# A state-space block on eight cores: upper channels on both partition halves, and a carried scan state multiplied into the leading decay

**Trace summary.** The page is one execution under the profiler, slowest core; times in us unless marked ns, Lnnn a source line. Parts: engine busy times, 40 slices in busy tenths (PEclk is TensorE's granted clock), DMA queues, the critical chain, the costliest instruction groups (busy, mean ns, idle before and its releaser), DMA issues.

```text
span 1232.3 us, 62868 instructions; the slowest of 8 cores (1212.9 to 1232.3 us)
## 1 busy us (share of the span) xinstructions
PE 1082.4 (88%) x27556; PEld 580.2 (47%) x27556; DVE 1082.3 (88%) x1114; ACT 844.6 (69%) x1317; POOL 998.9 (81%) x586
## 2 busy tenths in 40 slices
PE   6986898999988999998999999999989997779875
PEld 3433454555544545544455555555545554422353
DVE  3693798999998999999999999999999999878668
ACT  3576776777776767676767776777767775658535
POOL 3632798999998989999999898888899999736533
PEclk7998899999999999999999999999999999989977
DMA  5015654555555555555555555555555555512001
GB/s 163 1 60 137 154 144 128 147 135 146 138 138 134 143 129 146 138 138 144 133 149 156 138 139 138 140 147 146 142 145 142 143 149 158 133 45 62 25 1 52
DMA packets 150749, 152.39 MB, mean 124 GB/s; under 512 B 72927, under 2 KB 107360, under 8 KB 150476
## 3 DMA queue, kind: packets, MB, share of 16 engines
q1 hardware_dynamic: 150476, 148.37, 45.9%
HBM read 126.79 MB, written 21.50 MB: 120 GB/s over the span
## 4 chain that ended last, share of the span: by engine, by line
PE 47%; DVE 23%; issue 16%; POOL 7%; ACT 3%; SPq 2%; DMA 1%; ACTq 0%; POOLq 0%; DVEq 0%
PE ps L1064 21%; DVE arena L1383 19%; PE ps L1074 10%; PE ps L1031 4%; PE ps L1032 4%; POOL arena L310 3%; PE ps L1144 2%; ACT arena L760 1%; DVE arena L294 1%; POOL arena L629 1%; PE ps L972 1%; PE ps L1046 1%; POOL arena L592 1%; DVE u_hi L1367 1%; SPq L399 1%
## 5 line engine op out<-in xcount | busy, mean ns | idle before, releaser
L1383 DVE TENSOR_TENSOR_SCAN arena<-arena,ps 128x512 f32<-128x512 f32 x768 | 906.7, 1251 | 81.5 <-PE ps L1064 78.0
L310 POOL TENSOR_TENSOR arena<-arena 128x1024 f32<-128x1024 f32 x383 | 755.5, 1993 | 77.5 <-DVE arena L1383 74.4
L760 ACT ACTIVATE arena<-arena,expA 128x512 f32<-128x512 f32 x768 | 484.9, 713 | 113.8 <-PE ps L1074 105.6
L1064 PE MATMUL ps<-arena 64*32 64x128 f32 x24576 | 483.7, 281 | 87.9 <-issue 58.5
L1064 PEld LDWEIGHTS ps<-arena 64*32 64x32 f32 x24576 | 368.7, 106 | 339.0 <-issue 335.6
L1074 PE MATMUL ps<-arena,gather 128*32 128x512 f32 x1536 | 266.0, 613 | 9.2 <-POOL arena L310 4.2
L724 ACT ACTIVATE arena<-ps 128x256 f32<-128x256 f32 x64 | 31.1, 488 | 85.1 <-PE ps L1046 85.0
L1074 PEld LDWEIGHTS ps<-arena,gather 128*32 128x32 f32 x1536 | 45.8, 109 | 91.5 <-issue 76.9
L1031 PE MATMUL ps<-u_lo,xw_lo 128*128 128x512 f32 x128 | 72.7, 650 | 2.8 <-issue 1.5
L555 POOL TENSOR_TENSOR arena<-arena,u_hi 128x512 f32<-128x512 f32 x32 | 41.2, 1286 | 32.6 <-ACT arena L700 32.6
L1032 PE MATMUL ps<-u_hi,xw_hi 128*128 128x512 f32 x128 | 65.7, 595 | 0.0
(11 more groups left out here) (160 smaller groups left out, 827.1 us busy)
## 6 DMA issues: line engine op xcount, KB each, us to landing
arena<-delta_rows SPq DMA_DIRECT2D x384, 128.0 KB, 3.1
arena<-b_runs SPq DMA_DIRECT2D x256, 128.0 KB, 3.1
arena<-c_rows SPq DMA_DIRECT2D x256, 128.0 KB, 3.0
delta_rows<-arena SPq DMA_DIRECT2D x32, 256.0 KB, 2.6
delta_rows<-arena SPq DMA_DIRECT2D x32, 128.0 KB, 3.8
b_runs<-arena SPq DMA_DIRECT2D x256, 4.0 KB, 1.8
b_runs<-arena SPq DMA_DIRECT2D x4, 512.0 KB, 5.4
z_rows<-arena SPq DMA_DIRECT2D x8, 256.0 KB, 2.6
```

The lines of the kernel that those rows point to most:

```text
L310: return eng.tensor_tensor(ch.weighed(s)[:, :, flip], ch.span(s)[:, :, flip], c_row[:, :, flip], ALU.mult)
L760: act.activation(ch.span(s, a), delta_rep[:, g, :], ACT.Exp, scale=expA[:, ch.k, i:i + 1]).then_inc(decay_ready, 1)
L1064: mm = pe.matmul(to, du_t[ch.par][rows, k, g * CW:(g + 1) * CW], spots[rows, j, :, :], start=True, stop=True)
L1383: dve.tensor_tensor_scan(ch.span(s, a)[:, flip], ch.span(s, a)[:, flip], driven[:, :, a][:, flip], before, ALU.mult, ALU.add).then_inc(sca ...
```

**Timings so far.**

| what | value |
|---|---|
| time, median of 3 runs | 1258.23 us (1254.5 to 1262.67) |
| span of the profiled execution, slowest core | 1232.3 us |
| spans of the 8 cores | 1212.9 to 1232.3 us |
| TensorE busy | 1082.4 us (88%) |
| VectorE busy | 1082.3 us (88%) |
| ScalarE busy | 844.6 us (69%) |
| GpSimd busy | 998.9 us (81%) |
| chain that ended last | TensorE 47%, VectorE 23%, issue 16%, GpSimd 7% |
| first scan starts, last scan ends | 118.6 us, 1087.2 us |

**Task.**

```python
x_dbl = jnp.einsum('bkdl,kcd->bkcl', xs, x_proj_weight)
dts, Bs, Cs = jnp.split(x_dbl, [DT_RANK, DT_RANK + D_STATE], axis=2)
dts = jnp.einsum('bkrl,kdr->bkdl', dts, dt_projs_weight)
delta = jax.nn.softplus(dts + dt_projs_bias[None, :, :, None])
A = -jnp.exp(A_logs).reshape(K, D_INNER, D_STATE)
...
def step(hst, inp):
    u_t, d_t, B_t, C_t = inp
    hst = hst * jnp.exp(d_t[..., None] * A) + (d_t * u_t)[..., None] * B_t[:, :, None, :]
    return (hst, jnp.einsum('bkdn,bkn->bkd', hst, C_t))
...
ys = jnp.moveaxis(yL, 0, -1) + Dk[None, :, :, None] * xs
y01 = ys[:, 0:2] + ys[:, 2:4][..., ::-1]
y = y01[:, 0][..., inv_d] + y01[:, 1][..., inv_a]
```

**Patch.** The upper 64 channels lie on both partition halves: the first 32 of each 64 positions on partitions 0 to 63, the other 32 on 64 to 127, so their tiles are 256 columns wide instead of 512. The projection gives B, C and the 6 rows of dt, which ScalarE copies and a second small matmul widens to delta; before, the product of both weights was formed once at the start. y stays in PSUM: a matmul with the identity (in the first sweep with the diagonal of the skip weights, on u) begins each chunk's sum, and ScalarE copies the sum out, where before GpSimd added it. A scan starts from the constant 1.0, and GpSimd multiplies the first decay column by the last column of the previous chunk beforehand, for two steps (four columns) at a time. ScalarE makes the decays five steps ahead instead of three, and the sums go in units of 2, 4, 2 and 4 steps.

```diff
-AHEAD = 3
-
-SAVE_AT, ADD_AT = 5, 5
-ACT_AT = {"du": 2, "copy": 7}
+AHEAD = 5
+CARRY_AHEAD, CARRY_RUN = 3, 2
+
+SAVE_AT = 5
+ACT_AT = {"du": 2, "copy": 7, "softplus": 8}
 POOL_AT = {"times_u": (9, 10)}
 
-PE_PLAN = ("turn 0", "late 0", "fill 3", "turn 1", "fill 4", "late 1", "fill 5", "fill 6", "project 0", "fill 7", "project 1",
-           "fill 8", "fill 9", "sum 0 0", "fill 10", "sum 0 1", "fill 11", "sum 1 0", "next 0", "sum 1 1", "next 1", "next 2")
+UNITS = ((0, 1), (2, 3, 4, 5), (6, 7), (8, 9, 10, 11))
+NUNIT = len(UNITS)
+PE_PLAN = ("turn 0", "late 0", "fill 3", "turn 1", "fill 4", "late 1", "fill 5", "fill 6", "project 0", "carry_y", "fill 7", "project 1",
+           "fill 8", "sum 0", "fill 9", "fill 10", "sum 1 0", "fill 11", "sum 1 1", "next 0", "sum 2", "next 1", "next 2")
...
+        def side_rows(ap, direction, q):
+            return ap[:, direction * (L // 2):(direction + 1) * (L // 2)].rearrange("p (w x) -> p x w", x=HALF)[:, bass.ds(q * ROWS, ROWS), :]
+        def of_side(v, side):
+            return v.rearrange("p (w s x) -> p s w x", s=SIDES, x=HALF)[:, side, :, :]
+        def by_row(v):
+            return v.rearrange("p (w x) -> p w x", x=HALF)
+        def half_of(n):
+            return slice(n % 2 * DHI, (n % 2 + 1) * DHI)
+        def part(v, n, z):
+            return v[n % 2][z][half_of(n), :] if z else v[n % 2][z]
+        def unit_of(step):
+            return next(i for i, unit in enumerate(UNITS) if step in unit)
...
+            def finals(self, steps):
+                return hst_all[:, steps, :, self.last:self.last + 1]
+            def heads(self, steps):
+                return hst_all[:, steps, :, self.head:self.head + 1]
...
-                    for h in range(HALVES):
-                        sp.dma_start(c_dram[ch.par][:, h * NB * TB:(h + 1) * NB * TB].rearrange("n (k t) -> n k t", t=TB),
-                                     by_block(bc_raw[ch.d0 + NS:ch.d0 + 2 * NS, :])[:, h, :, :]).then_inc(bc_stored, 16)
+                    for side in range(SIDES):
+                        at = side * XD + NS
+                        sp.dma_start(of_side(c_dram[ch.par], side), by_row(bc_raw[at:at + NS, 0:TS])).then_inc(bc_stored, 16)
...
-                    sp.dma_start(delta_dram[ch.par][DLO:DI, :], t_l[0][ch.r0:ch.r0 + DHI, :]).then_inc(delta_stored, 16)
+                    for side in range(SIDES):
+                        sp.dma_start(delta_dram[ch.par][DLO:DI, side * TS:(side + 1) * TS], t_l[0][side * DHI:(side + 1) * DHI, 0:TS]).then_inc(delta_stored, 16)
...
-                    cols = bass.ds(ch.t0, T)
-                    pool.tensor_tensor(by_block(du[v]), in_time(t_l[v]), in_time(u_lo[:, ch.dir, cols] if v else u_hi[:, cols]), ALU.mult).then_inc(du_done, 1)
-                def add_sums(ch):
-                    if ch.kk == 2:
-                        return
-                    lo, hi, u0, u1, r = y_parts(ch)
-                    pool.wait_ge(y_copied, y_count(COPIES, ch, COPIES[ch.kk] - 1))
-                    pool.tensor_tensor(lo, y_st[0], lo, ALU.add).then_inc(y_added, 1)
-                    pool.wait_ge(y_copied, y_count(COPIES, ch, COPIES[ch.kk]))
-                    pool.wait_ge(y_added, y_count(ADDS_Y, ch, 1))
-                    pool.tensor_tensor(hi, y_st[1][r, :], hi, ALU.add).then_inc(y_added, 1)
-                    pool.wait_ge(y_added, y_count(ADDS_Y, ch, 2))
+                    if v:
+                        cols = bass.ds(ch.t0, T)
+                        pool.tensor_tensor(by_block(du[1]), in_time(t_l[1]), in_time(u_lo[:, ch.dir, cols]), ALU.mult).then_inc(du_done, 1)
+                    else:
+                        pool.tensor_tensor(du[0][:, 0:TS], t_l[0][:, 0:TS], u_hi[:, bass.ds(ch.s0, TS)], ALU.mult).then_inc(du_done, 1)
                 def pre(ch, nx):
                     for early in (ch, nx):
                         for v in range(2):
                             times_u(early, v)
+                def carry(ch, s):
+                    steps = slice(s, s + CARRY_RUN)
+                    pool.wait_ge(decay_ready, ch.n(NCOL, 2 * (s + CARRY_RUN)))
+                    pool.wait_ge(scan_done, previous(ch).n(NSCAN, 2 * (s + CARRY_RUN)))
+                    pool.tensor_tensor(ch.heads(steps), ch.heads(steps), previous(ch).finals(steps), ALU.mult).then_inc(carried, 1)
                 def body(ch, nx, then, kind):
                     for s in range(NSTEP):
                         if s in POOL_WEIGHS:
                             weigh(pool, ch, s, None if nx or s + 1 < NSTEP else 0).then_inc(weighted, 1)
-                        if not ch.first and s == ADD_AT:
-                            add_sums(previous(ch))
+                        if s % CARRY_RUN == 1:
+                            if s + CARRY_AHEAD < NSTEP:
+                                if ch.c:
+                                    carry(ch, s + CARRY_AHEAD)
+                            elif nx and nx.c:
+                                carry(nx, s + CARRY_AHEAD - NSTEP)
...
-                up, down = slice(0, DHI), slice(DHI, P)
-                silu_twice(dup_hi[0], acc_hi[:, q, :], cb[:, 1:2], hi_silu)
-                silu_twice(dup_hi[1][down, :], acc_hi[up, q, :], cb[up, 1:2], hi_silu)
-                silu_twice(dup_hi[1][up, :], acc_hi[down, q, :], cb[down, 1:2], hi_silu)
+                if q >= 2:
+                    act.wait_ge(hi_placed, 4 * (q - 1))
+                silu_twice(dup_hi[q % 2], acc_hi[:, q, :], cb[:, 1:2], hi_silu)
...
                 def softplus(ch, v):
-                    act.wait_ge(pre_filled, ch.n(2, v + 1))
+                    act.wait_ge(delta_filled, ch.n(1, 1))
                     if not ch.first:
                         act.wait_ge(du_done, ch.n(2, v - 1))
-                        act.wait_ge(delta_stored, ch.n(32, 0))
-                    act.activation(t_l[v], bank(2 * ch.made_in + v), ACT.Softplus, bias=dtb[:, 1 - v, ch.k:ch.k + 1]).then_inc(delta_done, 1)
+                        act.wait_ge(delta_stored, ch.n(48, 0))
+                    bias = dtb[:, 1 - v, ch.k:ch.k + 1]
+                    if v:
+                        to = t_l[1].rearrange("p (w s x) -> p s w x", s=SIDES, x=HALF)
+                        made = ps[:, 2 * ch.made_in:2 * ch.made_in + 2, 0:TS].rearrange("p s (w x) -> p s w x", x=HALF)
+                        act.activation(to, made, ACT.Softplus, bias=bias).then_inc(delta_done, 1)
+                    else:
+                        act.activation(t_l[0][:, 0:TS], bank(2 * ch.made_in)[:, TS:T], ACT.Softplus, bias=bias).then_inc(delta_done, 1)
 
                 def copy_bc(ch):
-                    act.wait_ge(pre_filled, ch.n(2, 1))
+                    act.wait_ge(xdbl_filled, ch.n(1, 1))
                     if not ch.first:
-                        act.wait_ge(bc_stored, ch.n(16 * HALVES, 0))
+                        act.wait_ge(bc_stored, ch.n(16 * SIDES, 0))
                         act.wait_ge(b_turned, ch.n(1, 0))
-                    r = slice(ch.d0, ch.d0 + 2 * NS)
-                    act.activation(by_block(bc_raw[r, :]), in_time(bank(2 * ch.made_in)[r, :]), ACT.Copy).then_inc(bc_copied, 1)
+                        act.wait_ge(delta_filled, ch.n(1, 0))
+                    act.activation(bc_raw[:, 0:TS], bank(2 * ch.made_in + 1)[:, TS:T], ACT.Copy).then_inc(bc_copied, 1)
...
-                def copy_sums(ch):
-                    lo, hi, u0, u1, r = y_parts(ch)
-                    if ch.kk == 0:
-                        act.activation(lo, u0, ACT.Copy, scale=dsum[:, 0:1]).then_inc(y_copied, 1)
-                        act.activation(hi, u1, ACT.Copy, scale=dsum[r, 1:2]).then_inc(y_copied, 1)
-                    act.wait_ge(summed, ch.n(3, 3))
-                    if ch.kk == 2:
-                        act.activation(lo, bank(Y_BANK), ACT.Copy).then_inc(y_copied, 1)
-                        act.activation(hi, bank(Y_BANK + 1)[0:DHI, :], ACT.Copy).then_inc(y_copied, 1)
-                    else:
-                        if ch.i:
-                            act.wait_ge(y_added, y_count(ADDS_Y, ch, 0))
-                        act.activation(y_st[0], bank(Y_BANK), ACT.Copy).then_inc(y_copied, 1)
-                        act.activation(y_st[1][r, :], bank(Y_BANK + 1)[0:DHI, :], ACT.Copy).then_inc(y_copied, 1)
...
+                def copy_sums(ch):
+                    lo, hi = y_parts(ch)
+                    act.wait_ge(summed, ch.n(NUNIT, NUNIT))
+                    act.activation(lo, bank(Y_BANK), ACT.Copy).then_inc(y_copied, 1)
+                    act.activation(hi, bank(Y_BANK + 1)[:, 0:TS], ACT.Copy).then_inc(y_copied, 1)
...
-                        act.activation(ch.span(s, a), delta_rep[:, g, :], ACT.Exp,
-                                       scale=expA[:, ch.k, i:i + 1]).then_inc(decay_ready, 1)
+                        to, deltas = ch.span(s, a), delta_rep[:, g, :]
+                        if g >= NJ:
```

(177 more changed lines are left out.)

201 lines of the change are left out of this document (85 added, 116 removed).

**Predicted.** The scan loop was taken as the bound, 30.2 us a chunk with VectorE scanning for 28.3. From 1258 us, 27 came off for the loop and 6 for prologue and tail: 1225 us, range 1198 to 1252.

**After the run.** The kernel now needs 12.9% more time.

The changed kernel takes 1418.54 us (median of 4 runs, 1415.37 to 1421.64) against 1256.37 us for the kernel before on the same chip: the ratio is 1.129, with a 95% interval of 1.125 to 1.133. It is 13% slower; 1225 us had been forecast. In some executions of a kernel the cores of one die show a lower granted clock and the time is up to a few per cent longer; the ratios in this document leave these out, the medians don't.

A forecast was written before the change was run, and what follows sets the result against it.

The forecast's parts named there:

- is relieved: ScalarE in the scan loop: the prediction said only that it is relieved, and gave no size.
- TensorE falls slightly: TensorE's work per chunk: savings of 1.9 and perhaps 2 us against additions of about 1.4 and 1 us.
- sums on four column groups: TensorE's first batch of sums, 1.91 us on two column groups against 1.06 on four: estimated to save 1.9 us a chunk.
- smaller projections: TensorE's projections in each chunk: expected to shrink by perhaps 2 us.
- put 2.4 us on: TensorE's added work a chunk: identity matmuls that carry y, about 1.4 us, and many small turns, about 1 us.
- 60 ns less a scan for a constant start: VectorE's scans, 1195 instead of 1255 ns: 28 of 32 chunks gain 1.4 us each, about 40 us in all.
- the doubt of the forecast: GpSimd's carry products, 3.4 us a chunk against about 2.9 us removed; VectorE's wait takes back a third of the gain.
- 0.57 us for a carry product: Fixed time of a GpSimd product, estimated from 1.29 us for 512 and 1.99 us for 1024 columns; six a chunk.
- The strongest way to the other side: GpSimd's late carries stall VectorE 0.4 us at each of six handshakes a chunk: 1293 us; slower by over 1% had 0.15.
- The ends: Prologue (no folding, fewer SiLUs) and tail (no shift) outside the scan loop: perhaps 6 us gained.

**Why the prediction was wrong.**

The forecast was 1225 us, a gain of 33 us; the kernel took 1418.54 us, a loss of 162 us.

**The main cause was the order of ScalarE's work, which the forecast did not cost at all.** The step that failed is its remark that ScalarE "is relieved". That is true of ScalarE's busy time (799.6 instead of 844.6 us) and beside the point, as nothing in the sum stood for what ScalarE's order makes TensorE wait. Before, ScalarE made the decays 3 steps ahead: it did the softplus of the coming projection at step 7, and the first decays of the next chunk at step 9. With decays 5 steps ahead and the softplus at step 8, those decays come at step 7, ahead of the softplus. They wait for their deltas and for free state tiles. The softplus waits behind them, and until it is done the pair of PSUM banks that the next fill of TensorE needs is not free. TensorE's fills waited 145.3 us for the softplus over the run, and at the lower granted clock (0.89 to 0.90 by core instead of 0.95 to 0.97 with the order put right) they took 32 us longer. With the softplus back at step 7, one number in the source, the kernel took 1288.18 us against 1244.75 us for the kernel before on that chip: a ratio of 1.035 instead of 1.129. Loading the deltas earlier, with the changed kernel's order kept, gave 1.123, no clear gain: the decays then waited for free tiles (129.0 instead of 65.8 us), and the fills still 123.2 us for the softplus.

**"TensorE falls slightly" was the second miss.** The forecast took 1.9 us a chunk off for sums on four column groups and 2 us for smaller projections, and put 2.4 us on, 1.5 us less in all. Measured with the order put right, TensorE's busy time fell by 0.3 us a chunk, and its idle time, which the forecast did not ask for, rose from 2.5 to 4.5 us. The gaps that ended 1.0 to 1.6 us after a 16 KB transfer of instructions rose from 1.6 to 4.1 us a chunk. This is where the remaining 3.5% lie. The layout needs 165 more instructions a chunk, above all 16 small matmuls, counted as 32, in place of each 4 transposes. That this number is the cause is not shown. With 96 instructions a chunk left out the ratio fell from 1.035 to 1.005, but TensorE's busy time fell by 33.7 us too, which is enough for nearly all of it, and the gaps after transfers shrank by 0.3 us a chunk only. With the two matmuls that carry y left out the ratio stayed at 1.035, but at a lower granted clock the busy time fell by 5.0 us only. Adding 48 instructions a chunk to the kernel before gave 1.033, with 69 us more of busy time. Why the clock fell without the carried y, and what fewer instructions at the same busy time would bring, stays open.

**The scans came out as forecast, and it did not matter.** 60 ns less a scan for a constant start, about 40 us in all: measured were 1195 instead of 1255 ns and 871.6 instead of 906.7 us. But in the changed kernel TensorE sets the pace. Once the order was right, a kernel whose scans took their start from the previous chunk, without GpSimd's products, took 1288.91 us, and the one with constant starts 1288.18 us.

**GpSimd, the doubt of the forecast, was mis-sized.** The estimate of 0.57 us for a carry product was drawn as a line through products of 512 and 1024 columns down to zero columns (it comes to 0.59 us); a product of 4 columns took 0.214 us. GpSimd's work was to grow by 0.5 us a chunk; its busy time fell from 998.9 to 955.3 us. The strongest way to the other side was to be these carries, late at each handshake: slower was right, at 1418.54 us and not the 1293 us of that rival, but for another reason. With GpSimd's products and VectorE's waits for them left out the ratio was 1.132 against 1.129, so they cost nothing that can be measured.

**The ends:** the prologue gave 8.6 us and the tail took 3.7 us, together 5 us where 6 were forecast.

**What to carry to other kernels.**

When a change moves how far ahead an engine works, write its new order of work down for one round and ask for each item what it waits for and which buffer the items behind it still hold; a relieved engine that works in order can stop the fastest one. Count instructions as well as busy time on an engine that runs some 50 short instructions a microsecond: pauses at equal counts of instructions, in the middle of a loop without waits, are a sign that the engine waits for its next block of instructions. To learn what the number of instructions is worth, look whether a trial left the busy time and the granted clock alone; here none did. A gain on one engine is worth only what the next slowest leaves of it.

**What the runs showed of the hardware.**

- A scan with a constant start took 1195 ns, one with its start read per partition 1255 ns (128 x 512, float32).
- A GpSimd product of 128 x 4 elements took 0.214 us. One of 256 columns took 0.733 us, of 512 columns 1.29 us, of 1024 columns 1.99 us: the line through the first two of these leads to 0.17 us at no columns, the line through the last two to 0.59 us.
- With the softplus first, 88 of TensorE's 120 gaps over 0.2 us came 126 to 127 or 252 to 254 matmuls after the last one, and they ended 1.4 us (median) after a 16 KB transfer of instructions that itself took 1.1 us.
- A float32 matmul is two matmuls and two weight loads in the trace, a float32 transpose one of each.
- 4.9 us of idle time were followed by 4 us at a mean granted clock of 0.61, where two fills took 3.64 instead of 2.37 us.
- Each switch between softplus and exponential loaded a table in 1.28 us. The Trainium skill (ScalarE: Activation LUTs, "What ACT_TABLE_LOAD costs") measures about 1283 ns for it, and the trace has 1283 ns for all 32 of one line. For a whole switch, with a drain, that section gives about 2.66 us; here 1.31 us passed from the end of the activation before the load to the start of the one behind it, at 63 of the 65 loads of the changed kernel, and the measurement decides.
